# Reading window positions twelve at a time instead of eight in the merges of a four-layer graph network

## The diff under test

The constant `MERGED` is the number of tiles whose window starts are read at a time. It goes from 8 to 12; nothing else is edited.

```diff
 BATCH = 4
-MERGED = 8
+MERGED = 12
```

## What the kernel has to compute

```python
# layer 1: additive attention, 4 heads of 32 channels
src, dst = projected[row], projected[col]
scores = jnp.einsum('ehc,hc->eh', jnp.tanh(src + dst), att)
scores = jnp.exp(scores - jnp.max(scores, axis=0, keepdims=True))
out = segment_sum(src * scores[:, :, None], col, num_segments=N)
normalizer = segment_sum(scores, col, num_segments=N)
out = out / jnp.maximum(normalizer, 1e-12)[:, :, None]
...
# layer 2: GATv2 attention, 2 heads of 128 channels
e = jax.nn.leaky_relu(xl[src] + xr[dst], 0.2)
alpha = _segment_softmax(jnp.einsum('ehd,hd->eh', e, att), dst, n)
out = segment_sum(xl[src] * alpha[..., None], dst, num_segments=n)
```

## The kernel as it stood

| what | before |
|---|---|
| median of three runs | 5023.64 us (5019.01 to 5024.31) |
| time of the profiled execution | 5020.42 us |
| span of the profiled execution | 5018.6 us |
| VectorE (DVE) busy | 2841.5 us, 57% |
| Pool busy | 2888.2 us, 58% |
| TensorE (PE) busy | 3947.0 us, 79% |
| 1938 to 2028 us (additive merge): DVE, POOL, PE busy | 59.51, 45.86, 31.40 us |
| granted TensorE clock in that stretch | 0.51 |

### One profiled run, no edit

One profiled execution on the slowest core, in us unless ns is written; L12 is line 12 of the kernel. 1 busy time (PEld: TensorE's weight loads), 2 busy tenths in 40 slices (PEclk: granted clock), 3 DMA queues, 4 the chain that ended last, 5 costly groups with the idle time before them and its releaser, 6 DMA issues. The chain is left out here.

```text
span 5018.6 us, 88896 instructions
## 1 busy us (share of the span) xinstructions
PE 3947.0 (79%) x22075; PEld 2192.5 (44%) x22075; DVE 2841.5 (57%) x8183; ACT 1627.8 (32%) x4348; POOL 2888.2 (58%) x3279
## 2 busy tenths in 40 slices
PE   3995928777777775478888888886379999999966
PEld 1443414444444442234444444443246656566532
DVE  7994032222222225645555555555668888888868
ACT  3772023333333332323333333332132222222216
POOL 0122355666666664555555565554268888888862
PEclk8997956777777776678898888887689999999989
DMA  2322522222222220233333333331056666666650
GB/s 78 99 75 86 157 69 54 57 58 58 58 57 56 57 57 13 76 93 96 98 95 97 96 96 95 98 97 32 1 99 104 104 105 104 104 104 104 105 102 13
DMA packets 376733, 402.33 MB, mean 80 GB/s; under 512 B 86057, under 2 KB 321718, under 8 KB 376342
## 3 DMA queue, kind: packets, MB, share of 16 engines
q0 software_dynamic: 151904, 198.72, 20.8%
q1 hardware_dynamic: 224694, 202.20, 14.6%
HBM read 312.91 MB, written 87.78 MB: 80 GB/s over the span
## 5 line engine op out<-in xcount | busy, mean ns | idle before, releaser
L921 POOL DMA_INDIRECT gathered<-table,sources x952 | 903.6, 949 | 600.2 <-issue 264.9
L1695 POOL DMA_INDIRECT sums<-gathered,idx x606 | 990.0, 1634 | 216.9 <-issue 165.1
L1557 PE MATMUL bank<-wide 128*128 128x512 bf16 x3636 | 852.4, 380 | 0.0
L1945 DVE TENSOR_REDUCE neg_raw<-bank 80x1 f32<-80x512 f32 (+1 forms) x404 | 277.0, 686 | 825.2 <-PE bank L1839 262.8
L921 POOL DMA_INDIRECT wide<-table,sources x464 | 440.3, 949 | 276.1 <-issue 124.4
L1557 PEld LDWEIGHTS bank<-wide 128*128 128x128 bf16 x3636 | 348.0, 98 | 364.8 <-issue 2.9
L1903 ACT ACTIVATE msg<-bank,neg_top 80x512 f32<-80x512 f32 (+1 forms) x404 | 276.0, 683 | 690.0 <-issue 349.0
L1959 DVE COPY edge_rows<-bank 128x320 f32<-128x320 f32 (+1 forms) x404 | 185.1, 458 | 349.3 <-remote 245.5
L1244 POOL TENSOR_TENSOR acc<-acc,msg 128x20 f32 x404 | 108.8, 269 | 424.3 <-issue 245.8
L1938 DVE TENSOR_TENSOR zact<-zact,bank 128x512 f32<-128x512 f32 x404 | 259.5, 684 | 123.7 <-ACT zact L1895 74.8
L1836 PE MATMUL bank<-zact,att_cells 128*32 128x512 f32 x808 | 289.7, 738 | 40.9 <-issue 39.6
(11 more groups left out here) (394 smaller groups left out, 7323.9 us busy)
## 6 DMA issues: line engine op xcount, KB each, us to landing
zact<-in_src_flat SPq DMA_DIRECT2D x202, 192.0 KB
edge_rows<-in_attr_rows SPq DMA_DIRECT2D x202, 128.0 KB
dst_pair<-local_rows SPq DMA_DIRECT2D x177, 128.0 KB
gathered<-table,sources POOLq DMA_INDIRECT x952
dst_pair<-local_rows SPq DMA_DIRECT2D x202, 64.0 KB
counts<-wide SPq DMA_DIRECT2D x4, 3000.0 KB
counts<-fm_ab SPq DMA_DIRECT2D x4, 3000.0 KB
wide<-counts SPq DMA_DIRECT2D x4, 3000.0 KB, 11.4
```

Of the source, the lines that this page charges most:

```text
L921: pool.indirect_dma_start(out=g[:, j, :], out_offset=None, in_=table, in_offset=bass.IndirectOffsetOnAxis(ap=mine, axis=0)).then_inc(rows_ ...
L1557: pe.matmul(k.bank[b][:, :], k.split[t.two][:, c, :], k.source_hot[t.two][:, b * CHUNK:(b + 1) * CHUNK], start=first, stop=c == PARTS - 1, ...
L1695: pool.indirect_dma_start(out=k.sums[j], out_offset=bass.IndirectOffsetOnAxis(ap=k.idx[t.slot][:, j:j + 1], axis=0), in_=out_rows(t)[:, j, ...
L1945: dve.tensor_reduce(raw, score_bank(t), AX.X, ALU.max, negate=True).then_inc(top_found, 1)
```

## Measured

New time over old: 1.0014, so close to no change.

| what | before | after |
|---|---|---|
| median | 5023.04 us (31 runs) | 5029.41 us (31 runs) |
| ratio after / before | | 1.0014, 95% interval 1.0008 to 1.002 |
| time of the profiled execution | 5020.42 us | 5029.68 us |
| additive merge, in the trace | 88.6 us | 87.4 us |
| attention merge, in the trace | 126.2 us | 135.2 us |

The account below looks back on a forecast made before the run. The prediction took holes for position reads on VectorE (additive merge) and on nearly full VectorE and Pool (attention merge) as the bound; gains of 4.3 + 5.1 = 9.4 us gave 5014.2 us, range 5008 to 5020 us.

Parts of the forecast that it names:

- a read as a nearly fixed price: Both merge stages: a read of window positions costs about 0.48 us whatever its length, plus about 0.03 us for each register.
- The additive merge: VectorE sets the end; two reads of twelve cost 0.48 us less than three of eight, 9 x 0.48 = 4.3 us gained.
- The attention merge: Pool's smaller saving decides: 0.51 us a group, 4.1 us for eight full groups, 5.1 us gained with about 1 us more.
- the lead-in and the last group: Attention merge, outside its eight full groups: about 1 us of gain for the lead-in and the short last group.
- the path that sets the end: Barriers stand behind both merges, so what they give back, 9.4 us in sum, should reach the kernel's end.
- The strongest other side: Longer reads outgrow registers or are split: about 0.5 us in each of 40 steps, near 5034 us; slower by over 0.2%: 0.05.
- The sum: Both merges' gains together, 4.3 + 5.1 = 9.4 us, giving 5014.2 us for the kernel.

## Afterwards

### Why the prediction was wrong

**The main cause.** Each read of window positions is a hole, idle time of its engine ahead of the next add. The change makes the attention merge read its second list, the node windows whose maxima are subtracted, six positions at a time instead of four. By the times measured here, a read takes its values four at a time only when it starts at a place of the table that is a multiple of four; the values that remain, or all of them when it starts elsewhere, go singly. Per group, VectorE's second list took three reads of 0.34 us (1.03 us) before and takes 0.82 + 1.41 us = 2.23 us after, while the first list only fell from 3 x 0.60 = 1.79 to 2 x 0.85 = 1.70 us. Together 2.82 us became 3.93 us, 1.1 us more in a group; by estimate 8.9 us in the eight full groups. Pool pays the same kind of price, reads of 0.79 and 1.40 us where it had 0.32. The attention merge went from 126.2 to 135.2 us. With that list read in eights from multiples of four, on both engines, and all else of the change kept, the merge took 127.6 us and the kernel was even with the one before (ratio 1.0, 0.999 to 1.0009).

**The step that failed: a read as a nearly fixed price.** The prediction took the hole of 0.73 us ahead of eight adds and the one of 0.54 us ahead of the last two adds, and put the difference down to six registers: 0.03 us for a register and 0.48 us for a read, whatever its length. So fewer reads had to be a gain, and nothing was charged for the second list's growing from four values to six. The two holes were measured rightly, but their difference is not a price for six registers. Reads timed by themselves, behind all other work, show two values at 0.53 us, four at 0.35, six at 0.81 (1.40 off a multiple of four), eight at 0.60 and twelve at 0.85 us. The part that does not grow is about 0.1 us (0.347 - 0.254, with 0.254 us for each further four), a fifth of the 0.48 us assumed. The short read at the tail was of another kind than the full ones, and the line through the two points gave the fixed part nearly all of the cost.

**The additive merge: right in direction, mis-sized.** All its full groups keep starts and lengths that are multiples of four, so little more than the small fixed part can be saved, by the reads alone 1.79 - 1.70 = 0.1 us a group: 88.6 became 87.4 us in the changed kernel, and 87.1 us with the additive merge changed alone, where 4.3 us of gain were forecast. Its last group of ten tiles gained almost nothing either: 0.60 + 0.54 us of reading became 1.07 us. The reads explain about 0.8 of the 1.2 to 1.5 us; the rest was not taken apart.

**The attention merge: wrong in direction.** The forecast was 5.1 us of gain: 0.51 us a group from one of Pool's three holes, taken as fixed at 0.69 us, and about 1 us for the lead-in and the last group, for which no row was given. The measured change is 9.0 us of loss; with the attention merge changed alone the stage took 134.4 us and the kernel 1.0018 times as long as before (1.0008 to 1.0028). The lead-in, from the first subtraction to the first scaling, grew too, from 9.9 to 10.6 us. That reads are holes on both engines and stand on the path that sets the end was right, and this is why the loss came through: one group grew from 13.02 to 14.45 us, on VectorE by 1.1 us of reads and by 0.35 us of a longer wait for Pool (0.59 against 0.24 us). As VectorE waits there for Pool, Pool's own holes count as much: they grew from 2.05 to 3.40 us, 1.35 of the 1.43 us. How the loss divides between the two engines over all groups was not tested, since every run changed both.

**The strongest other side.** The prediction's rival was that a read of twelve outgrows the registers or is issued as separate reads, at about 0.5 us for each longer step, near 5034 us. It named the right place, the longer reads, and the wrong mechanism. Twelve values from a multiple of four are recorded as one read of 0.85 us, the additive merge, where all full steps are of twelve, lost nothing, and loading still more registers made the attention merge shorter (127.6 against 135.2 us). That its time lay nearer to the 5029.41 us measured is luck. What went value by value was the list of six, whose length nobody chose: it is half of the constant.

**The sum.** The stages give -1.2 + 9.0 = 7.8 us for one pair of traced executions; the medians of 31 runs give 6.4 us. They are not expected to agree closely: the code ahead of the additive merge is the same in all of these kernels, and yet that merge began anywhere from 1937.7 to 1946.7 us in the traced executions. The lengths of the two stages are steadier than the time of the kernel, and the verdicts on the cause rest on them.

### What to carry to other kernels

A batch size also sets the starts and lengths of every list derived from it: work out each list for each step, and keep both at multiples of four where the list is read into registers. Here, reading two values more than needed was cheaper than reading a list of six (eight took 0.60 us, six 0.81 or 1.40). Do not draw a fixed cost from a tail row until its kind is known to be that of the full rows: the queue's own records of the reads in the trace of before (0.34, 0.54 and 0.60 us for four, two and eight values) would have shown it.

### What the runs showed of the hardware

On VectorE, reads of n 32-bit values from one partition into registers took, from a place of the table that is a multiple of four: 0.30 us for 1, 0.53 for 2, 0.74 for 3, 0.35 for 4, 0.59 for 5, 0.81 for 6, 1.03 for 7, 0.60 for 8, 1.07 for 10, 0.85 for 12, 1.10 for 16. That is about 0.09 us, 0.25 us for each four and 0.21 to 0.24 us for each single value. A read that started off a multiple of four did not get back to fours: eight values took 1.85 us from place 1 and 1.84 us from place 2, and both ranges hold a whole aligned four. Four values were 0.96 to 0.97 us from places 1, 2 and 3. Pool's reads were a little shorter (0.32 us for four, 0.56 for eight, 0.81 for twelve) and were just as uneven (0.79 and 1.40 us for six).

The Trainium skill, "DMA: Bandwidth & Descriptors", section "Latency and other measured facts", gives such a load a floor of about 600 ns and says that the compiler unrolls it by four. The runs here differ on the floor, 0.30 us for one value and 0.35 us for four, and the measurement decides. The Trainium skill, "SBUF — State Buffer", section "Specifications (TRN2)", gives the memory lines of 16 bytes, the size of four such values; the runs agree with a boundary of that size, but do not show whether the line or the instruction makes it.
